# A state-space block with a quantized feed-forward: a reordered path to the first scan, and products of zeros ahead of the first turns of x

### What does this kernel compute?

```
x = x + mamba(layernorm(x))            # x: 4 sequences x 512 tokens x 512
x = x + ffn(layernorm(x))

def mamba(h):                          # 1024 channels, 16 states, 4 taps, R = 32
    x, gate = split(h @ W_in.T)
    x = silu(conv_b + sum_j conv_w[:, j] * shift(x, j))      # u in the kernel
    ts, B, C = split(x @ W_x.T)        # each: rms norm
    dt = softplus(ts @ W_dt.T + b_dt)
    state[t] = state[t-1] * exp(dt[t] * A) + dt[t] * x[t] * B[t]
    y = (state * C).sum() + x * D
    return (y * silu(gate)) @ W_out.T

def ffn(x):                            # 4-bit weights, scales and zeros by group
    gate, up = split(x @ dequant(W_gu))
    return (silu(gate) * up) @ dequant(W_down)
```

### What was edited?

1. Start. Blocks 2 and 3 of x are normalised by ScalarE, 0 and 1 by VectorE as before; the turns go block by block, block 1 last. Ahead of them TensorE makes seven products of the identity with zeros, into a bank that the features later overwrite.
2. Features. The last tile is one f32 product straight from u, in place of three from its parts. The means of squares are one product that spreads them too; the inverse root is Ln and Exp on ScalarE, in place of Sqrt, a reciprocal, a copy and a turn.
3. The first softplus is made in two halves (history and own tokens), the sum partly on VectorE. GpSimd makes the diagonals of A during the input product.
4. Order. Units of history move by a slot (five before the first scan, two in slot 5), the first contraction is split in two, gates 1 to 5 are spread over the way to slot 1, gates 6 and 7 go to slots 8 and 12, and the SiLU of the gates is done in two parts (slots 3 and 26).
5. Placement: wo and a_diag change places, and the pair of weight tiles 0 and 4 of the feed-forward.

```diff
-    UNITS_AT = {s: (s + 6,) for s in range(-6, -2)} | {0: (4,), 1: (5, 6), 2: (7, 8)} | {
-        s: (s + 6,) for s in range(3, UNITS_H - 6)}
+    WARM_UP = 7
+    CATCH_UP, BLANK_SLOT, PAD_SLOT = NG4 + 1, 14, GROUPS - 5
+    UNITS_AT = {s: (s + 5,) for s in range(CATCH_UP)} | {CATCH_UP: (CATCH_UP + 5, CATCH_UP + 6)} | {
+        s: (s + 6,) for s in range(CATCH_UP + 1, UNITS_H - 6)}
...
+def norm_apply_act(act, n, blocks, done):
+    act.wait_ge(n.rstd_done, 2)
+    for t in blocks:
+        act.activation(n.dst[:, t, :], n.src[:, t, :], ACT.Identity, bias=n.offset[:, t:t + 1],
+                       scale=n.rstd[:, t:t + 1]).then_inc(done, 1)
...
                 pe.wait_ge(id_done, 1)
-                for k in range(KH):
-                    for t in range(TB):
-                        if k == 0:
-                            pe.wait_ge(norm1.xn_done, t + 1)
-                        last = pe.transpose(tp[k][:, P * t:P * (t + 1)], x_raw[:, t, P * k:P * (k + 1)], ident[:, :])
-                    last.then_inc(tp_done, 1)
+                pe.wait_ge(pad_blank, 1)
+                for _ in range(WARM_UP):
+                    pe.matmul(fp, ident[:, :], b_pad[:, 0].rearrange("p n x -> p (n x)"), start=True, stop=True)
+                for t, ready, count in ((0, norm1.xn_done, 1), (2, xn_act, 1), (3, xn_act, 2), (1, norm1.xn_done, 2)):
+                    pe.wait_ge(ready, count)
+                    for k in range(KH):
+                        turned = pe.transpose(tp[k][:, P * t:P * (t + 1)], x_raw[:, t, P * k:P * (k + 1)], ident[:, :])
+                        if t == 1:
+                            turned.then_inc(tp_done, 1)
...
+                    if m == DT - 1:
+                        pe.wait_ge(u_done, DT)
+                        pe.matmul(fp[0:SF, :], wxraw[:, m, :], u[:, m, :], start=False, stop=True).then_inc(wx_used, 1)
+                        return
...
+                pe.matmul(rinv_p, gmean[:, 0:SF], square[:, :], start=True, stop=True).then_inc(ms_done, 1)
+                gate(1)
+                first_dt_product()
                 dt_product(1)
...
+                act.activation(rinv_p, rinv_p, ACT.Ln, bias=eps[0:SF, 0:1]).then_inc(rms_done, 1)
+                act.wait_ge(rms_done, 1)
+                act.activation(rinv_p, rinv_p, ACT.Exp, scale=-0.5).then_inc(rinv_done, 1)
+                gate_raw(1)
...
-                for s in range(-LEAD_DT, GROUPS + 1):
+                arguments(0)
+                turn_gain(0)
+                arguments(1)
+                arguments(2)
+                gate(3)
+                arguments(3)
+                contract(0, (0,))
+                turn_gain(1)
+                arguments(4)
+                contract(0, (1,))
+                turn_carry(0)
+                arguments(5)
+                dt_product(2)
+                gate(4)
+                gate(5)
+                for s in range(1, GROUPS + 1):
...
+                dve.wait_ge(first_soft, EXP_H)
+                dve.tensor_scalar(first_w[:, h], first_e[:, h], 1.0, None, ALU.add).then_inc(first_step, 1)
+                first_rest(h, W_H, EXP_H)
+                dve.wait_ge(first_step, REST_H)
+                dve.tensor_tensor(dt[:, 0, h], dt[:, 0, h], first_e[:, h], ALU.subtract).then_inc(first_step, 1)
+                dve.wait_ge(first_step, SUM_H)
+                dve.wait_ge(first_soft, LN_H)
+                dve.tensor_tensor(dt[:, 0, h], dt[:, 0, h], ln_one[:, h], ALU.add).then_inc(first_step, 1)
...
+                    if s == NG4 - 1:
+                        silu_gates(0, LATE_GATES)
...
+                    if s == GROUPS - 6:
+                        silu_gates(LATE_GATES, DT)
```

More of the change, by code:

```diff
@@ L79, in norm_std, with norm_apply @@
     act.activation(n.std[:, :], n.var_e[:, :], ACT.Sqrt).then_inc(n.std_done, 1)
-def norm_apply(dve, n):
+def norm_apply(dve, n, blocks):
     dve.wait_ge(n.std_done, 1)
@@ L85, in norm_apply @@
     dve.wait_ge(n.rstd_done, 1)
-    for t in range(n.blocks):
+    if n.offset is not None:
+        dve.scalar_tensor_tensor(out=n.offset[:, :], in0=n.mv[:, :, 0], scalar=-1.0, in1=n.rstd[:, :],
+                                 op0=ALU.mult, op1=ALU.mult).then_inc(n.rstd_done, 1)
+    for t in range(blocks):
         dve.tensor_scalar(n.dst[:, t, :], n.src[:, t, :], n.mv[:, t, 0:1], n.rstd[:, t:t + 1],
                           ALU.subtract, ALU.mult).then_inc(n.xn_done, 1)
+def norm_apply_act(act, n, blocks, done):
[3 more added lines that the diff above has]
+                       scale=n.rstd[:, t:t + 1]).then_inc(done, 1)
 class Region:
@@ L204, in build @@
         prod, dt = at("prod", [P, RP, 4, OWN]), at("dt", [P, 3, L])
+        first_e, first_w = (prod[:, 0, 2 * i:2 * i + 2, :].rearrange("p n t -> p (n t)") for i in range(2))
         at = Region(nc, scan_at, 32 * KB)
@@ L229, in build @@
         widths = [min(PC, 2 * INTER - PC * p) for p in range(PAIRS)]
-        later = [(at(f"wg_hi{p}", [P, KH, widths[p]], F32R), at(f"wg_lo{p}", [P, KH, widths[p]], F32R))
-                 for p in range(1, PAIRS)]
+        wg = {p: (at(f"wg_hi{p}", [P, KH, widths[p]], F32R), at(f"wg_lo{p}", [P, KH, widths[p]], F32R))
+              for p in (1, 2, 0, 3, 5)}
         wd_hi, wd_lo = at("wd_hi", [P, FT, H], F32R), at("wd_lo", [P, FT, H], F32R)
@@ L329, in args_of @@
         def args_of(h):
-            return {1: state[0], 2: state[1]}.get(h, args_p)
+            return {0: state[0], 2: state[1], 4: state[1]}.get(h, args_p)
         def softplus_begin(engine, d):
             grown = dt[:, d % 3, :]
-            engine.wait_ge(soft_done, LN * d + EXP)
+            engine.wait_ge(soft_done, LN * (d - 1) + EXP)
             engine.tensor_tensor(grown, grown, expo[:, :], ALU.add).then_inc(sum_step, 1)
@@ L600, in dt_product, with first_dt_product @@
                 def dt_product(d):
[L602 to L606, removed]
+                    if d >= 2:
+                        pe.wait_ge(carry_done, d - 1)
                     pe.matmul(dtp[d][:, :], wd[:, P * d:P * (d + 1)], ts[:, :], start=True,
                               stop=True).then_inc(dtp_done, 1)
-                for m in range(DT - RU, DT - 2):
-                    features(m)
+                def first_dt_product():
+                    pe.wait_ge(ts_done, 1)
+                    pe.wait_ge(consts_done, 5)
+                    pe.matmul(dtp_first[0], wd[:, 0:P], ts[:, 0:HIST + 1], start=True, stop=True).then_inc(dtp_done, 1)
+                    pe.matmul(dtp_first[1], wd[:, 0:P], ts[:, HIST + 1:], start=True, stop=True).then_inc(dtp_done, 1)
+                features(DT - 3)
                 gate(0)
                 features(DT - 2)
-                gate(1)
                 features(DT - 1)
@@ L617, in _ @@
                 pe.wait_ge(late_in, 16 * 4)
[L618 to L629, removed]
+                pe.matmul(rinv_p, gmean[:, 0:SF], square[:, :], start=True, stop=True).then_inc(ms_done, 1)
+                gate(1)
+                first_dt_product()
                 dt_product(1)
                 pe.wait_ge(bc_done, 2)
-                pe.wait_ge(rms_done, 1)
+                pe.wait_ge(g_raw, 1)
                 for t in range(TB):
@@ L636, in _ @@
                 last.then_inc(bt_made, 1)
-                gate(4)
-                gate(5)
+                gate(2)
                 def turn_gain(d):
                     pe.wait_ge(dtuh_done, d + 1)
-                    pe.wait_ge(*((carry_done, 1) if d == 1 else (soft_done, LN * d + RELU)))
+                    if d == 0:
+                        pe.wait_ge(first_soft, RELU_H)
+                    elif d == 1:
+                        pe.wait_ge(g_raw, 4)
+                    elif d in GATE_TILES:
+                        pe.wait_ge(g_raw, d + 3)
+                    else:
+                        pe.wait_ge(soft_done, LN * (d - 1) + RELU)
                     for t in range(HB):
-                        last = pe.transpose(tp_dtu[:, P * t:P * (t + 1)], dtu_h[:, d % 2, P * t:P * (t + 1)],
+                        last = pe.transpose(tp_dtu[d][:, P * t:P * (t + 1)], dtu_h[:, d % 2, P * t:P * (t + 1)],
                                             ident[:, :])
@@ L656, in arguments @@
                     if h == 0:
-                        pe.wait_ge(b_placed, BT)
[L658 to L663, removed]
+                        pe.wait_ge(g_raw, 2)
+                        pe.wait_ge(feat_done, 1)
+                    elif h == 1:
+                        pe.wait_ge(soft_done, RELU)
+                    elif h == 2:
+                        pe.wait_ge(b_placed, BT)
+                        pe.wait_ge(g_raw, 3)
                     else:
-                        pe.wait_ge(weighted_done, {3: 1}.get(h, h))
+                        pe.wait_ge(weighted_done, {3: 2, 4: 3, 5: 4}.get(h, h))
                     for i in range(2):
@@ L670, in arguments, with contract @@
                     last.then_inc(args_done, 1)
[L672 to L678, removed]
```

(134 more changed lines are left out.)

206 lines of the change are left out of this document (101 added, 105 removed).

### What does the profiler show before the change?

One profiled execution on the slowest core, in us unless ns is written; L12 is line 12 of the kernel. 1 busy time (PEld: TensorE's weight loads), 2 busy tenths in 40 slices (PEclk: granted clock), 3 DMA queues, 4 the chain that ended last, 5 costly groups with the idle time before them and its releaser, 6 DMA issues.

```text
span 350.9 us, 4846 instructions; the slowest of 8 cores (341.1 to 350.9 us)
## 1 busy us (share of the span) xinstructions
PE 287.5 (82%) x1634; PEld 198.8 (57%) x1634; DVE 263.1 (75%) x318; ACT 198.8 (57%) x405; POOL 203.0 (58%) x182
## 2 busy tenths in 40 slices
PE   0499989887748879879688795977999698999995
PEld 0387766453325436445454453545666387889894
DVE  4788976634756695995988989689694879988842
ACT  3458575784473764964948777367650535343430
POOL 1328674267920594692866959482620539777950
PEclk9999999875566987978989999698999769999999
DMA  6916203894000000000000000000050631564101
GB/s 129 230 69 190 83 6 82 185 325 209 3 0 0 0 2 1 2 1 0 0 2 0 3 0 1 2 0 2 8 135 22 171 120 36 152 183 133 42 21 60
DMA packets 12320, 22.87 MB, mean 65 GB/s; under 512 B 2413, under 2 KB 3925, under 8 KB 12168
## 3 DMA queue, kind: packets, MB, share of 16 engines
q1 hardware_dynamic: 12296, 22.57, 22.6%
HBM read 21.60 MB, written 0.96 MB: 64 GB/s over the span
## 4 chain that ended last, share of the span: by engine, by line
PE 56%; DVE 19%; issue 12%; ACT 5%; POOL 5%; DMA 2%; SPq 1%; DVEq 0%; POOLq 0%
PE bank L702 10%; PE bank L51 6%; PE bank L52 6%; PE bank L53 6%; PE bank L681 5%; PE bank L668 5%; DVE bank L1220 5%; PE bank L596 5%; DVE prod L1230 4%; PE bank L712 3%; POOL gain L1381 3%; DMA wraw<-w_in 2%; PE bank L734 2%; DVE e_hist L1207 1%; ACT bank L959 1%
## 5 line engine op out<-in xcount | busy, mean ns | idle before, releaser
L1220 DVE TENSOR_TENSOR_SCAN bank<-bank,gain 128x1024 f32<-128x1024 f32 x32 | 73.3, 2290 | 6.6 <-ACT bank L972 6.1
L1381 POOL TENSOR_TENSOR gain<-dtu_o,bb 128x1024 f32<-128x1024 f32 x32 | 75.2, 2351 | 2.7 <-DVE bank L1220 2.7
L702 PE MATMUL bank<-prod,ident 128*128 128x256 f32 x256 | 73.6, 438 | 2.0 <-DVE prod L1230 2.0
L702 PEld LDWEIGHTS bank<-prod,ident 128*128 128x128 f32 x256 | 54.0, 218 | 29.0 <-issue 14.2
L1207 DVE TENSOR_TENSOR e_hist<-bank,dtu_t 128x1024 f32<-128x1024 f32 x32 | 38.9, 1220 | 34.9 <-ACT bank L959 34.6
L668 PE MATMUL bank<-a_diag,tail_dt 32*128 32x512 f32 x128 | 41.3, 743 | 23.6 <-DVE e_hist L1207 19.6
L972 ACT ACTIVATE bank<-dt,a_neg 128x255 f32<-128x255 f32 x128 | 53.0, 463 | 0.0
L959 ACT ACTIVATE bank<-bank 128x1024 f32<-128x1024 f32 x32 | 32.1, 1010 | 32.2 <-PE bank L668 32.1
L1230 DVE TENSOR_TENSOR prod<-bank,cc 128x1024 f32<-128x1024 f32 x32 | 38.9, 1216 | 0.6
L1390 POOL TENSOR_TENSOR gain<-gain,carry 128x4 f32<-128x4 f32 x32 | 8.3, 260 | 42.7 <-ACT carry L984 41.7
L668 PEld LDWEIGHTS bank<-a_diag,tail_dt 32*128 32x128 f32 x128 | 11.0, 206 | 37.4 <-issue 32.1
(11 more groups left out here) (180 smaller groups left out, 595.0 us busy)
## 6 DMA issues: line engine op xcount, KB each, us to landing
wraw<-w_in SPq DMA_DIRECT2D x16, 256.0 KB, 4.8
q<-qw_gu SPq DMA_DIRECT2D x12, 256.0 KB, 4.2
bb<-bc_scratch SPq DMA_DIRECT2D x4, 512.0 KB, 8.7
cc<-bc_scratch SPq DMA_DIRECT2D x4, 512.0 KB, 13.7
wo<-w_out SPq DMA_DIRECT2D x1, 2048.0 KB, 19.7
q_late<-qw_gu SPq DMA_DIRECT2D x8, 256.0 KB, 3.7
q_late<-qw_d SPq DMA_DIRECT2D x6, 256.0 KB, 4.1
x_raw<-x SPq DMA_DIRECT2D x4, 256.0 KB, 6.5
```

The costliest lines, as they stand in the source:

```text
L702: last = pe.matmul(yp, ident[:, :], prod[:, s % RP, n, :], start=False, stop=(g4 == NG4 - 1 and n == 3))
L1220: dve.tensor_tensor_scan(state[s % 2], state[s % 2], gain[:, s % RG].rearrange("p n t -> p (n t)"), 0.0, ALU.mult, ALU.add).then_inc(h_don ...
L1381: pool.tensor_tensor(gain[:, s % RG], dtu_o[:, d % 2:d % 2 + 1, :].broadcast_to([P, 4, OWN]), bb[:, 4 * g4:4 * g4 + 4, :], ALU.mult).then_ ...
```

### How long did it take before?

| | |
|---|---|
| time, median of 3 | 352.17 us (349.25 to 353.38) |
| the profiled execution | 352.68 us, span of its slowest core 350.9 us |
| busy, share of the span | TensorE 82%, VectorE 75%, GpSimd 58%, ScalarE 57% |
| granted TensorE clock, 15 to 58 us | 1.00 |
| the same, 78 to 89, 89 to 104, 104 to 114 us | 0.50, 0.61, 0.59 |
| the same, 114 to 137, 183 to 206 us | 0.85, 1.00 |
| scan starts, the first four slots | 79.44, 88.69, 99.25, 111.21 us |

### What did the forecast say?

From the start to the sixth scan no engine is full and a chain of short steps sets the time; 3, 5, 4 and 11 us off, together 23, give 352 - 23 = 329 us, 320 to 340 in 8 of 10 cases.

### Did it help?

Run time went down by 3.1%.

The changed kernel took 339.10 us (median of 4, 338.22 to 339.71) against 350.71 us for the kernel before in the same comparison: a ratio of 0.969, with a 95% interval of 0.961 to 0.977. On a second chip it took 338.75 against 348.43 us, a ratio of 0.973 (0.967 to 0.979). In some executions of either kernel one die shows a lower clock and the time is longer; ratios and intervals leave these out, so they differ a little from the quotient of the medians. The profiled execution took 338.22 us, the span of its slowest core 336.4 us.

The account below looks back on a forecast made before the run.

Parts of the forecast that it names:

- The start: Start of the kernel: split normalising of x and products of zeros keeping TensorE at its faster clock take 3 us off.
- From u to ts: Last remainder to ts, 9.5 us before: one f32 product, square, means product, Ln, Exp and ts make about 4.5; 5 us off.
- From ts to the first scan: 21.7 us before: halved first softplus, earlier arguments and split contraction leave about 17.7 us; 4 us off.
- From the first to the sixth scan: 44.7 us before: table load for SiLU, five gates and catch-up slot still cost some; 34 us taken, 11 us off.
- the pattern behind the sixth scan: From the sixth scan on: four scans repeat in 23.4 us, which the change hardly touches.
- The prediction's own rival: First slots: five gates at TensorE's lower clock hold up every argument, later gates lengthen two periods; about 357 us; slower 0.03.
- Behind that: Later slots: gates 6 and 7 and a second SiLU may give back 1 to 3 us.

### Why was the prediction nearly right up to the first scan and wrong behind it?

**The main cause of what was measured.** The change made the kernel 3.1% faster (ratio 0.969, 339.10 against 350.71 us) mainly because its first scan starts 9.3 us earlier (68.9 against 78.2 us, medians over cores; by stages of the traces, as no run undid this part alone). On the median core nothing behind it was gained: from first to seventh scan it takes 48.3 us instead of 46.1, the next three slots gave 2.6 us, the following 22 took 2.8 us back, and the feed-forward is as long as before (89.6 us). The forecast was 329 us (320 to 340), 23 us off: 12 us up to the first scan and 11 us from there to the sixth. The median core lost 7.5 us (343.0 to 335.6 us), and the slowest, which is the time, 11.6 us.

**The start: 3 us forecast, 0.5 us measured.** The prediction took the split normalising of x and a TensorE kept busy by products of zeros to bring the input stage forward by 3 us. The first input product did start 1.6 us earlier (15.3 against 16.9, medians; 15.15 against 18.27 on core 1), but the last SiLU of u, the end of that stage, only 0.5 us (45.2 against 45.7; 45.03 against 46.87 on core 1). The input stage is by then at VectorE's pace: in the stretch from 36 to 42 us VectorE is busy 5.83 of 6 us, TensorE 5.32.

```profile
36.00:42.00 6.00, 5.32 (x24) 3.72 (x22) 5.83 (x13) 2.71 (x4) 2.19 (x2) 1.00 0.27 77
```

The products of zeros themselves brought little: without them the first scan came 2.0 us later, but the time rose by only 1.2 us (339.91 against 338.75 us), and the intervals of the two ratios overlap.

**From u to ts: right.** 5 us were forecast. On core 1 the way from the last SiLU of u to ts shrank from 10.15 us (46.87 to 57.02) to 5.02 (45.03 to 50.05), and on the other cores as much. What the forecast did not say: the old way had room for three gate products (gates 1 to 3). The kernel before with this step alone, gates 2 and 3 put behind ts, took 350.88 us against 349.66, no gain: its first scan came only 2.1 us earlier, as four gates then kept TensorE for 7.2 us between ts and the first arguments. That the step needs the gates moved behind the first arguments as well is likely, but no run moved them alone.

**From ts to the first scan: right.** 4 us were forecast; by the medians it fell from 22.4 to 18.7 us, 3.7 us (18.1 to 19.8 us over the cores). How much of it the halved softplus brought and how much the moved gates was not tried.

**From the first to the sixth scan: the step that failed.** The prediction took 11 us off here, 44.7 us down to 34, and held that the pattern behind the sixth scan would hardly change. By the medians the stretch went from 40.8 to 36.6 us, 4.2 us, and the next step, sixth to seventh scan, lost 6.4 us (5.3 to 11.7). Three things were wrong in that term.

- Its base: the 44.7 us came from a core at a lower clock. Its granted clock was 0.50 between the first two scans, against 0.88 to 0.94 on cores 0 to 3, whose median was 40.8 us, so 4 us of the gain were never there.
- Its end: the doubled unit (two units of history in one slot, to catch up) is in slot 5, behind the start of the sixth scan. So the cost of catching up fell outside the stretch, and the sum to the seventh scan rose from 46.1 to 48.3 us.
- Its content: work that left the way to the first scan was put into these slots, and there it is on the chain. With a quarter of the products in gates 4 and 5, first to seventh scan fell by 3.8 us (48.2 to 44.4). Without the SiLU's two table loads (1.28 us each) fifth to sixth scan fell from 6.8 to 4.45 us. Without the doubled unit sixth to seventh fell from 11.7 to 8.6 us, at the same granted clock of 0.50; what keeps it above the 5.3 us of the kernel before was not parted further. The three were not taken away together.

The prediction's own rival, in which gates meet TensorE's lower clock and hold up the arguments so that the slots get no shorter, came true in part: with these gates the second to third scan took 10.5 us at a granted clock of 0.69 to 0.72 and 7.5 us at 0.98 to 1.00. Its price of 357 us did not, since the 9.3 us ahead of the first scan stayed.

**Behind that: not forecast.** The prediction allowed 1 to 3 us for later gates and the second SiLU, and 2.8 us were lost between tenth and 32nd scan. That the sizes agree is luck, as that stretch goes with TensorE's clock in the runs: four slots take 23.2 to 23.7 us at a granted clock of 0.85 or 0.86, 20.2 to 21.9 us at 0.92, and 20.2 to 20.8 us at 1.00. The same 124 products of TensorE on two cores of the changed kernel (us; PE, PEld, DVE, ACT, POOL busy; PEclk):

```profile
149.70:170.00 20.30, 16.81 (x124) 9.83 (x120) 19.01 (x15) 15.56 (x36) 16.84 (x19) 1.00 0.00 1
...
155.30:179.00 23.70, 20.12 (x124) 11.56 (x120) 19.13 (x16) 15.69 (x36) 16.97 (x19) 0.86 0.00 1
```

Two edits show how little a saving in the first slots means by itself. With gates 4 and 5 thinned, 3.8 us saved by the seventh scan ended as 1.0 us in the time. With one unit of history in every slot, only 0.8 us was left at the tenth scan, but the tenth to 32nd took 108.1 us instead of 112.9, and the time fell by 4.1 us to 334.61. In the stretch compared microsecond by microsecond, TensorE had been busy 0.70, 0.17 and 0.26 us in three microseconds ahead of a fall of the clock, and without the doubled unit the gap was one microsecond and the clock stayed. That the even spacing keeps the clock up in the other slots too is read from these traces; no run changed the clock alone.

So the range held the time (339.1 us in 320 to 340), at its edge, but the forecast gain of 23 us was twice the measured one, and its part behind the first scan did not come.

### What carries over to other kernels?

When steps are taken out of a startup chain, list the filler work that used to hide in their waits and cost it at its new place; here two gates (where they met TensorE's lower clock), two table loads and one doubled unit each became a link of the chain. Follow a reordered pattern one slot beyond the place where it is back in step, since that is where a catch-up is paid. Compare stages by the median over cores before sizing a gain from one core: here the core that the forecast was read from was 4 us off the median in the very stretch that was to shrink. And look at the gaps that a schedule leaves on TensorE in the long steady part: one unit of history in every slot took 4.8 us off that part and 4.1 us off the time, while the 3.8 us that thinner gates saved in the first slots came to 1.0 us.

### What did the runs show of the hardware?

The granted clock in the profile's windows reads 1.00 for the first 12 us of the changed kernel, yet the weight loads of the products of zeros are 0.85 us apart up to 7.86 and 0.43 us from 8.46 on (on the slowest core). So at the start the column says 1.00 also where the spacing is that of half the rate; the spacing has to be read. By 12.05 the turns of x run at the faster spacing: 16 of them in 2.19 us, where the kernel before took 3.04 us for 13.

A switch of ScalarE's table set costs 1.28 us in the trace: on core 1 the activation before it ends at 97.42, the load starts at 97.44, the SiLU at 98.73. The Trainium skill, "ScalarE: Activation LUTs", section "What ACT_TABLE_LOAD costs", gives about 1283 ns for the load, which the trace bears out, and about 1380 ns of drain on top; here the SiLU starts 0.01 us after the load ends, so the drain is not seen in this place and the measurement decides.

The sum over the history (a scan of 256 elements, 0.68 to 0.78 us elsewhere on this core) took 2.04 us where GpSimd's gain product had begun ahead of it. The changed kernel's timeline, core 1:

```profile
113.72 2.35 POOL L1488 TENSOR_TENSOR gain<-dtu_o,bb 128x1024 f32<-128x1024 f32 x1
...
114.58 2.04 DVE L1261 TENSOR_TENSOR_SCAN tail_dt<-one,dt 128x256 f32<-128x256 f32 x1
```

It ends at 116.62, 0.55 us after GpSimd's product. The Trainium skill, "SBUF — State Buffer", section "Who interferes with whom", says that a VectorE instruction with two SBUF inputs contends with a GpSimd instruction that reads SBUF, that their shared pair of ports is an exclusive lock, and that the order of issue decides which of the two blocks; this trace agrees. At 136.60 it was the other way round: the scan began 0.1 us ahead of the product and took 0.71 us, and the product took 2.74 us. The longer scan makes 1.35 us of the 11.7 us of that slot, and in the run with one unit in every slot, where the two do not meet, the same scan took 0.69 us.
